# A macaron block (mixture of experts, selective scan, mixture of experts): replicas of the scan laid out side by side per channel, DRAM-backed broadcast loads, the scan section moved from tiles 74 to 664 to tiles 66 to 672, shared experts' tiles first, and a rearranged start

### Which function is being tuned?

```python
x = x + 0.5 * ffn(layernorm(x))      # layer 0
x = x + mixer(layernorm(x))
x = x + 0.5 * ffn(layernorm(x))      # layer 1

# ffn: 64 experts of inner size 88, top 8 of 64 within 4 of 8 groups; shared expert of inner size 176
scores = sigmoid(x @ gate_w.T); ...; rw = normalised top-8 scores * 2.5
out = sum_e rw[:, e] * mlp_e(x) + mlp_shared(x)       # mlp: silu(x @ g.T) * (x @ u.T) @ d.T

# mixer: D = 128 channels, N = 64 states, 1024 steps per sequence
left, right = split(x @ W_up + b_up)
x = silu(causal_conv3(left) + conv_b)
delta = softplus(x @ W_delta + b_delta); Bm = x @ W_B + b_B; Cm = x @ W_C + b_C
h[d, n] = exp(delta[d] * A[d, n]) * h[d, n] + delta[d] * Bm[n] * x[d]      # step by step in time
y[d] = sum_n h[d, n] * Cm[n]
out = ((y + D_skip * x) * silu(right)) @ W_down + b_down
```

### What does the change do?

1. On the 128 partitions of a replica group the order becomes channel-major (channel, then its 4 states) instead of state-major. `delta` and `delta * x` are first stored to DRAM (four stores each per block), then loaded by one DMA of 1 MB each, whose source repeats 32 rows of 2048 numbers four times; a macro's C rows come by one DMA (four rows repeated 32 times, the repeat outermost). The constants for spreading B, for A and for the fold are permuted to match. SyncE's queue takes a macro's C rows ahead of a block's stores and replicas.
2. The 128 macros span the slots 66 to 672. The first block's mixer steps are put into slots 49 to 62, and routing of job 2 is spread by hand.
3. The two tiles of the shared expert, which don't need routing weights, are the first of each job instead of the last; in the down products the late tiles shift, and `ROWS_OUT` may come two slots later.
4. Start: the first high halves of the weights and the low half of the tokens are made on VectorE instead of ScalarE and GpSimd, the logits of job 0 get a bank and a wait of their own, its routing is laid in eight parts over slots 0 to 7, and `keep_warm` adds 32 matmuls of zeros (7, 2, 6, 7 and, in slot 7, 10) into a bank that nothing reads then.
5. On GpSimd the Newton step of the layer norm comes before the second `term`; on VectorE `low_halves` comes after the steps of the slot.

```diff
@@ -28,11 +28,13 @@
...
+SHARED_TILES, MERGED = 2, 1
...
 HIGHS = {2: 2, 4: 3, 5: 4, **{QUAD * (c - 3): c for c in range(5, QUADS)}}
-LOWS = {1: 1, 5: 2, 6: 3, **{QUAD * (c - 2): c for c in range(4, QUADS)}}
+LOWS = {1: 1, 7: 2, 9: 3, 11: 4, 13: 5, **{QUAD * (c - 2): c for c in range(6, QUADS)}}
...
@@ -51,7 +53,7 @@
...
 MACROS = NBLK * SETS
-FIRST_SLOT, LAST_SLOT = 74, 664
+FIRST_SLOT, LAST_SLOT = 66, 672
...
@@ -68,8 +70,7 @@
...
-EXTRA = {"first job": 11, "first block": 54, "first decays": 64, "last job": LAST_SLOT + 9}
-GAPS = sorted([*range(16, 54, 5), *range(58, FIRST_SLOT, 4), *map(macro_start, range(MACROS))])
+EXTRA = {"first job": 13, "first block": 52, "first decays": 60, "last job": LAST_SLOT + 9}
...
@@ -122,8 +123,9 @@
...
 LAST_PARTS = ((0, 7), (7, 13), (13, 16), (16, 18), (18, 23))
-ROUTED = {0: 5}
-for _slot, _part in enumerate(LAST_PARTS):
+FIRST_PARTS = ((3, 7), (7, 9), (9, 12), (12, 14), (14, 17), (17, 18), (18, 20), (20, 23))
+ROUTED = {0: 7}
+for _slot, _part in enumerate(FIRST_PARTS):
...
@@ -131,14 +133,14 @@
...
     if not _last:
-        ROUTED[_j] = next(s for s in range(_j * TILES - 4, 0, -1) if s not in TAKEN and
+        ROUTED[_j] = next(s for s in range(_j * TILES - 2, 0, -1) if s not in TAKEN and
...
         TAKEN.add(put(PREPARE, ROUTED[_j], _j, ROWS_OUT))
-    _at = max(SPLITS[_j - 1] + 3, ROUTED[_j - 1] - 10, 7, MIXED_AT[_blk] + 2 if _layer else 0)
+    _at = max(SPLITS[_j - 1] + 3, ROUTED[_j - 1] - 10, 9, MIXED_AT[_blk] + 2 if _layer else 0)
...
     _exp = put(PREPARE, exponentials_at(max(_at + 1, ROUTED[_j - 1] - 2)), _j, RSTD)
-    SCORED[_j] = put(PREPARE, _exp + 3, _j, TANH)
+    SCORED[_j] = put(PREPARE, _exp + (3 if _j > 2 else 4), _j, TANH)
...
@@ -148,10 +150,11 @@
...
 LN_MEAN, LN_VAR, LN_RSTD, LN_SPREAD, LEFT, RIGHT, TAP, CONV, CONV_X, DELTA, BC, EXPS = range(12)
+MIXED_STEPS = []
...
     if _n == 0:
-        _steps = {LN_MEAN: 50, LN_VAR: 52, LN_RSTD: EXTRA["first block"], LN_SPREAD: 56, LEFT: 58, RIGHT: 58, TAP: 58,
-                  CONV: 59, CONV_X: 60, DELTA: 62, BC: 62, EXPS: EXTRA["first decays"]}
+        _steps = {LN_MEAN: 49, LN_VAR: 50, LN_RSTD: EXTRA["first block"], LN_SPREAD: 54, LEFT: 55, RIGHT: 55, TAP: 55,
+                  CONV: 56, CONV_X: 57, DELTA: 58, EXPS: EXTRA["first decays"], BC: 62}
...
@@ -207,13 +211,14 @@
...
     elif _j == 2:
-        _laid = [(SCORED[2] + 3 + 3 * k, *_part) for k, _part in enumerate(
+        _laid = [(_slot, *_part) for _slot, _part in zip(
+            (57, 59, 61, 63, 64, 65, 68, 70),
...
         put(PREPARE, _at, _j, ROUTE, *_part, not all(k in NO_PORT for k in range(*_part)))
-    assert _laid[-1][0] < ROUTED[_j] < _j * TILES - 2
+    assert _laid[-1][0] < ROUTED[_j] < _j * TILES
...
@@ -221,8 +226,8 @@
...
     if slot <= 11:
-        return {6: (0,), 7: (1,), 8: (2, 3), 9: (4,), 10: (5, 6), 11: (7, 8)}.get(slot, ())
-    late = {3: (), 4: (0,), 5: (1, 2)}
+        return {3: (0,), 4: (1,), 8: (2,), 9: (3, 4), 10: (5, 6), 11: (7, 8)}.get(slot, ())
+    late = {3: (), 4: (), 5: (0,), 6: (1, 2), 7: (3, 4)}
...
@@ -256,6 +261,9 @@
...
         rep = [[part(WAYS * (D_RING + U_RING), 2 * WAYS * n + k) for k in range(2 * WAYS)] for n in range(2)]
+        rep_delta, rep_dx = [[arena[:, (WAYS * (D_RING + U_RING) + 2 * WAYS * n + k) * BLK:
+                                    (WAYS * (D_RING + U_RING) + 2 * WAYS * n + k + WAYS) * BLK] for n in range(2)]
+                             for k in (0, WAYS)]
...
@@ -300,6 +308,8 @@
...
+        delta_rows, dx_rows = [nc.dram_tensor(name, [NBLK, CH, WAYS * BLK], F32).ap() for name in ("delta_rows", "dx_rows")]
...
@@ -351,8 +364,10 @@
...
         def job_products(j, step):
+            if j == 0 and step == SCALE:
+                product(("logits", 0), s_lst, 1)
             for at, name, read, count in ((MEAN, "mean", s_sq, j + 1),
-                                          (VAR, "var", s_lst, j + 1),
+                                          (VAR, "var", s_lst if j else s_v, j + 1),
...
@@ -431,18 +446,16 @@
...
+                for ready, rows, source, stored in ((s_dl, delta_rows, m_sq, s_dlst), (s_dx, dx_rows, m_cent, s_dxst)):
+                    sp.wait_ge(ready, n + 1)
+                    for c in range(WAYS):
+                        sp.dma_start(rows[n][:, c * BLK:(c + 1) * BLK], source[c * CH:(c + 1) * CH, :]).then_inc(stored, 16)
...
                     sp.wait_ge(s_scan, WAYS * SETS * (n - 1))
-                sp.wait_ge(s_dl, n + 1)
-                for c in range(WAYS):
-                    for s in range(WAYS):
-                        sp.dma_start(rep[n % 2][c][s * CH:(s + 1) * CH, :], m_sq[c * CH:(c + 1) * CH, :])\
-                            .then_inc(s_rep[n % 2], 16)
-                sp.wait_ge(s_dx, n + 1)
-                for c in range(WAYS):
-                    for s in range(WAYS):
-                        sp.dma_start(rep[n % 2][WAYS + c][s * CH:(s + 1) * CH, :], m_cent[c * CH:(c + 1) * CH, :])\
-                            .then_inc(s_rep_x[n % 2][c], 16)
+                for rows, to, stored, done in ((delta_rows, rep_delta, s_dlst, s_rep), (dx_rows, rep_dx, s_dxst, s_rep_x)):
+                    sp.wait_ge(stored, 16 * WAYS * (n + 1))
+                    sp.dma_start(to[n % 2], rows[n].unsqueeze(1).broadcast_to([CH, WAYS, WAYS * BLK])).then_inc(done[n % 2], 16)
...
@@ -450,30 +463,27 @@
...
                     sp.wait_ge(s_bcst[n % 2], 16 * (n // 2 + 1))
-                for s in range(WAYS):
-                    row = STATE + WAYS * q + s
-                    sp.dma_start(c_row[u % C_RING][s * CH:(s + 1) * CH, :],
-                                 bc_rows[row:row + 1, n * BLK:(n + 1) * BLK].broadcast_to([CH, BLK]))\
-                        .then_inc(s_crow[u % C_RING], 16)
+                rows = bc_rows[STATE + WAYS * q:STATE + WAYS * (q + 1), n * BLK:(n + 1) * BLK]
+                sp.dma_start(c_row[u % C_RING], rows.unsqueeze(0).broadcast_to([CH, WAYS, BLK])).then_inc(s_crow[u % C_RING], 16)
...
-            store_bc(0)
-            replicate(0)
+            for step in sorted((BC, EXPS), key=lambda step: MIXED_STEPS[0][step]):
+                (store_bc if step == BC else replicate)(0)
...
             for m in range(MACROS):
-                n, k = m // SETS + 1, m % SETS
-                if n < NBLK:
-                    if k == 12:
-                        store_bc(n)
-                    if k == 14:
-                        replicate(n)
...
                     load_c_rows(m + C_RING - 1)
+                n = m // SETS + 1
+                if n < NBLK:
+                    if IN_MACRO[MIXED_STEPS[n][BC]][0] == m:
+                        store_bc(n)
+                    if IN_MACRO[MIXED_STEPS[n][EXPS]][0] == m:
+                        replicate(n)
...
@@ -505,6 +515,17 @@
...
+            def logit_products(dst):
+                for t in range(SUB):
+                    i = mm(dst[:, BLK // 2 + t * EXPERTS:BLK // 2 + (t + 1) * EXPERTS], cent[:, t * P:(t + 1) * P],
+                           gate_w_sb[:, :])
+                return i
...
+            def keep_warm(count):
...
+                for _ in range(count):
+                    mm(SPREAD, xh[:, 3 * BLK:3 * BLK + P], xh[:, 3 * BLK:4 * BLK])
...
@@ -512,10 +533,9 @@
...
                     pe.wait_ge(s_sq, j + 1)
-                    variance(dst, sq)
-                    for t in range(SUB):
-                        i = mm(dst[:, BLK // 2 + t * EXPERTS:BLK // 2 + (t + 1) * EXPERTS], cent[:, t * P:(t + 1) * P],
-                               gate_w_sb[:, :])
+                    i = variance(dst, sq)
+                    if j:
+                        i = logit_products(dst)
...
@@ -567,7 +587,7 @@
...
                     pe.wait_ge(s_xlo, j + 1)
-                for w, name, ready in ((wg, "g", s_g), (wu, "u", s_u))[0:2 if i < TILES - 1 else 1]:
+                for w, name, ready in ((wg, "g", s_g), (wu, "u", s_u))[0:2 if i != MERGED else 1]:
...
@@ -576,13 +596,13 @@
...
                 j, i = divmod(t, TILES)
-                if i < ROUTED_TILES:
+                if i >= SHARED_TILES:
...
                     pe.wait_ge(s_xadd, j)
-                rows = slice(0 if i < TILES - 1 else P // 2, P)
+                rows = slice(0 if i != MERGED else P // 2, P)
...
@@ -605,15 +625,25 @@
...
+            pe.wait_ge(s_zeros, 1)
+            keep_warm(7)
             pe.wait_ge(s_centre, 16)
+            prepare(0, MEAN)
+            keep_warm(2)
             pe.wait_ge(s_const, 2)
-            for step in FIRST_STEPS:
-                if step == VAR:
-                    pe.wait_ge(s_gate_w, 16 * 3)
-                prepare(0, step)
+            prepare(0, VAR)
+            pe.wait_ge(s_gate_w, 16 * 3)
+            dst = free_bank(("logits", 0))
+            pe.wait_ge(s_cent, 1)
+            logit_products(dst).then_inc(s_logits, 1)
+            keep_warm(6)
+            prepare(0, SCALE)
+            keep_warm(7)
...
                     gate_up(t)
```

(116 more changed lines are left out.)

### What did one profiled run look like?

The page is one execution under the profiler, slowest core; times in us unless marked ns, Lnnn a source line. Parts: engine busy times, 40 slices in busy tenths (PEclk is TensorE's granted clock), DMA queues, the critical chain, the costliest instruction groups (busy, mean ns, idle before and its releaser), DMA issues.

```text
span 2008.5 us, 25684 instructions
## 1 busy us (share of the span) xinstructions
PE 1916.1 (95%) x7888; PEld 816.3 (41%) x7888; DVE 1673.4 (83%) x2553; ACT 1241.0 (62%) x1867; POOL 1633.2 (81%) x1623
## 2 busy tenths in 40 slices
PE   7999899999999999999999999999999999999999
PEld 3444333444334443343434433444344334334444
DVE  4645898899999998899999999899998989997533
ACT  4435667666776676676766766666667666664322
POOL 3646788898888899888988999788898898988454
PEclk9999999999999999999999999999999999999999
DMA  6001110210020002100110012000200120010000
GB/s 244 0 1 35 40 22 22 60 31 19 22 61 27 21 22 56 40 22 16 45 50 22 22 33 57 27 22 22 67 23 16 32 64 27 22 32 6 1 6 6
DMA packets 43338, 68.46 MB, mean 34 GB/s; under 512 B 13632, under 2 KB 14400, under 8 KB 42816
## 3 DMA queue, kind: packets, MB, share of 16 engines
q1 hardware_dynamic: 43200, 66.82, 11.6%
HBM read 45.80 MB, written 4.19 MB: 25 GB/s over the span
## 4 chain that ended last, share of the span: by engine, by line
PE 40%; DVE 12%; issue 7%; POOL 5%; ACT 5%; SPq 3%; DMA 0%; DVEq 0%; ACTq 0%; POOLq 0%
PE bank L488 40%; DVE arena L949 3%; DVE bank L939 3%; POOL arena L1060 2%; DVE hid L920 2%; POOL hid L1049 2%; DVE route L836 2%; ACT arena L750 2%; SPq L444 2%; SPq L439 1%; ACT L783 1%; ACT silu_g L758 1%; SPq L455 0%; ACT L799 0%; DMA arena<-bc_rows 0%
## 5 line engine op out<-in xcount | busy, mean ns | idle before, releaser
L1049 POOL TENSOR_TENSOR hid<-hid,rw 128x512 f32<-128x512 f32 x704 | 895.8, 1285 | 167.6 <-DVE hid L920 127.1
L758 ACT ACTIVATE silu_g<-bank 128x512 f32<-128x512 f32 x736 | 426.7, 596 | 623.6 <-PE bank L488 620.5
L488 PE MATMUL bank<-hid,wd 128*128 128x512 f32 x1472 | 759.0, 599 | 15.6 <-DVE x L929 8.0
L1060 POOL TENSOR_TENSOR arena<-arena 128x512 f32<-128x512 f32 x512 | 653.1, 1277 | 114.5 <-DVE arena L949 41.6
L920 DVE SCALAR_TENSOR_TENSOR hid<-bank,silu_g 128x512 f32<-128x512 f32 x736 | 488.2, 680 | 253.5 <-PE bank L488 150.7
L488 PE MATMUL bank<-xh,wu_high 128*128 128x512 f16 x1440 | 431.0, 381 | 40.7 <-DVE hid L920 39.1
L488 PE MATMUL bank<-xh,wg_high 128*128 128x512 f16 x1472 | 442.0, 382 | 16.2 <-ACT silu_g L758 12.6
L939 DVE TENSOR_TENSOR bank<-bank,arena 128x512 f32<-128x512 f32 x512 | 354.7, 693 | 25.4 <-PE bank L488 19.1
L488 PEld LDWEIGHTS bank<-hid,wd 128*128 128x128 f32 x1472 | 271.5, 190 | 158.1 <-issue 53.3
L949 DVE TENSOR_TENSOR_SCAN arena<-arena,carry,bank 128x512 f32<-128x512 f32 x256 | 327.7, 1280 | 9.0
L750 ACT ACTIVATE arena<-arena,a_neg 128x512 f32<-128x512 f32 x512 | 327.4, 710 | 1.4
(11 more groups left out here) (102 smaller groups left out, 847.7 us busy)
## 6 DMA issues: line engine op xcount, KB each, us to landing
arena<-bc_rows SPq DMA_DIRECT2D x512, 64.0 KB, 2.0
arena<-m_sq SPq DMA_DIRECT2D x128, 64.0 KB, 2.0
arena<-m_cent SPq DMA_DIRECT2D x128, 64.0 KB, 2.0
arena<-weights_in SPq DMA_DIRECT2D x11, 512.0 KB, 11.3
wd<-wd_in SPq DMA_DIRECT2D x2, 1472.0 KB, 12.4
bc_rows<-bc_sb SPq DMA_DIRECT2D x8, 256.0 KB, 2.2
out<-x SPq DMA_DIRECT2D x8, 256.0 KB, 2.1
x<-x_in SPq DMA_DIRECT2D x1, 1792.0 KB, 20.0
```

The costliest lines, as they stand in the source:

```text
L488: return pe.matmul(dst, lhsT, rhs, start=start, stop=stop)
L758: act.activation(silu_g[to, t % S_RING * BLK:(t % S_RING + 1) * BLK], bank[of, at(("g", t)), :], ACT.Silu, scale=1.0 / WS).then_inc(s_silu, 1)
L1049: pool.tensor_tensor(h, h, rw[:, j % 2 * BLK:(j % 2 + 1) * BLK], ALU.mult).then_inc(s_hid, 1)
L1060: pool.tensor_tensor(s, s, c_row[u % C_RING], ALU.mult).then_inc(s_term, 1)
```

### How long did it take before?

| what | value |
|---|---|
| time, median of 3 runs | 2009.06 us (2008.72 to 2011.78) |
| profiled execution: its own time, its span | 2010.34 us, 2008.5 us |
| TensorE (PE) busy | 1916.1 us, 95% of the span |
| VectorE (DVE) busy | 1673.4 us, 83% |
| GpSimd (POOL) busy | 1633.2 us, 81% |
| ScalarE (ACT) busy | 1241.0 us, 62% |
| mean granted TensorE clock | 0.995 |
| largest single groups | `hidden` on GpSimd x704 at 1285 ns; down products x1472 at 599 ns; `term` on GpSimd x512 at 1277 ns; the scans on VectorE x512 at 1280 and 1220 ns |
| replica DMAs | `arena<-m_sq` x128, `arena<-m_cent` x128, `arena<-bc_rows` x512, 64 KB each, 2.0 us to landing |

### What did the forecast say?

The prediction took TensorE as the bound, with only its idle time to win. Its terms, -16 - 2 - 4 + 3 + 1 = -18 us, gave 1991 us, between 1970 and 2008.

### What happened to the run time?

The kernel now needs 0.89% less time.

The changed kernel takes 1991.2 us (median; 1988.43 to 1993.18) against 2008.89 us; the ratio is 0.9911, 95% interval 0.9898 to 0.9924, so 18 us less. The profiled execution has a span of 1988.7 us against 2008.5 us.

The account below looks back on a forecast made before the run.

Parts of the forecast that it names:

- What bounds the kernel: Whole span: TensorE sets the time and is idle only 92 us; the change removes no product, so only idle time can be won.
- 16 us from spreading the 128 macros over 606 slots and not 590: Scan stretch: 2.7% more TensorE work per macro to hide in saves 16 us, a quarter of the idle time.
- 2 us from the DMAs: Scan stretch: fewer, larger DMAs with C rows ahead of replicas cut GpSimd's 12.1 us of waits, 2 us on the path.
- The rival, late first replicas: First block: replicas through DRAM land late, tighter start and end stall TensorE 20 us, 2018 us; slower by over 0.2%: 0.07.
- Start: 4 us won and 3 us lost for the zeros: First 50 us: earlier splits and routing-free down products win about 4 of 14.8 us idle; 32 added matmuls lose 3 us.
- End: 1 us lost: Kernel's end: may lose 1 us, since the last block's mixer finishes eight slots later.

### Why was the prediction right in its total and wrong in its steps?

The prediction said 1991 us and the kernel takes 1991.2 us. The sum was right by luck: its largest term was ten times too large, and two others were too small. Of the gain of 18 us, about 10 us are won before slot 20, by a rearranged start and by TensorE at its full rate there. The other 7 us come from the new replica transfers and the longer window together: with both put back the kernel took 1997.21 us (ratio 0.9948 against 0.9911). The longer window for the scans, from which the prediction took nearly all, gives about 1.6 us by itself, and loses 9 us without the new transfers.

**What bounds the kernel: right.** TensorE was to stay the bound, with idle time as the only thing to win. It was idle 92.4 us before and is idle 70.4 us after; its time per gate product didn't move (382 and 381 ns). What idle time leaves out is the rate at the start, which won 2.8 us.

**16 us from spreading the 128 macros over 606 slots and not 590: mis-sized by ten.** With the window alone put back to slots 74 to 664 the kernel took 1991.88 us, ratio 0.9919 against 0.9911. Idle time of TensorE rose by only 3.0 us, its busy time fell by 1.5 us (13.8 us at half clock and not 20.5), and the end past slot 664 is 1.6 us shorter. The step assumed that idle time is a shortage of VectorE time spread evenly over the stretch. It is made of short waits of 0.9 us on average, most of them for the product and the silu, 46.4 us before and 45.7 us after; over the whole span of the changed kernel they are 43.9 us with the old window and 52.0 us with the new one. The longer window took away waits for inflows and layer norms instead, 12.6 us. That the waits for product and silu depend on the order of the work inside a macro, which 2.7% more length leaves as it is, fits this but wasn't tried.

**2 us from the DMAs: too small.** With the transfers small again and queued as before, the kernel took 5.3 us more at the old window and about 17 us more at the new one. The prediction named GpSimd's 12.1 us of waits for C rows, but not what lay behind them: SyncE's queue. A block's 32 replica transfers took 20.7 us to issue, and C rows stood behind them. With large replicas and only the C rows small, those waits stayed away and the kernel was as fast (ratio 0.9905), so it isn't the size of the C rows. What was not tried is large replicas in the old queue order, or small ones in the new; how much of it is the order stays open.

**The rival, late first replicas: right as a mechanism, and on the other side.** The fear was that replicas through DRAM land late when the first macro is at slot 66. VectorE waits 1.2 us for them. With the small transfers kept and the window moved, VectorE waited 10.2 us for them, TensorE 7.0 us behind that, and the kernel took 2006.34 us, no better than before the change (ratio 0.9994). The two parts depend on each other: by slot 80 that kernel is 8.2 us late, and it loses another 10.4 us in the stretch of the scans behind it.

**Start: 4 us won and 3 us lost for the zeros; measured 9.8 us won.** This is the other failed step, in sign for the zeros. The prediction counted idle time only and priced the 32 matmuls of zeros at 12 us of TensorE's time, 382 ns each. That is how long one takes, and the next starts before it has ended: the page has 1472 gate products busy for 442 us, 0.30 us each, and the trace has the 32 zeros at 9.3 us, 3.2 us of it the first seven at the low rate, and the ten in slot 7 at 2.3 us. Without the zeros the silu of slot 20 came 2.8 us later, as the eight variance products take 1.84 us and not 1.02 us, and each gate product 0.63 us and not 0.38 us: at 1.2 GHz and not at 2.4. So the zeros win, and even the ten in slot 7 cost only 0.6 us. The Trainium skill says in "TensorE: Matmul & The Clock Gate", section "What's actually happening", that TensorE starts at 1.2 GHz and goes to 2.4 after it has been busy; the durations here agree, 0.63 against 0.38 us for the same product.

The remaining 7.0 us are the rearrangement, as the kernel without zeros shows against the one before. It wins 3.3 us ahead of slot 0 and 5.8 us in slots 5 to 8, and gives 2.1 us back by slot 20. The first part is a shorter chain, read from the timelines and not undone by itself: the variance is used 2.4 us earlier even without the zeros, as it no longer waits for the logits, and the low half takes 0.69 us on VectorE and not 1.48 us on GpSimd. In slots 5 to 8 TensorE stood still 3.06 us for the routing of job 0 before, and 0.4 us after. With this routing back in five parts and its rows due in slot 5, and the ten zeros left out, slot 20 was 5.8 us late and the kernel took 1996.38 us (ratio 0.9942). TensorE waited 2.4 us for the routing there, and 4.5 us for low halves of the weights that were left in their new place, so the share of the routing isn't told apart from theirs.

**End: 1 us lost; measured 1.6 us.** From slot 664 on 171.16 us against 169.52 us, with the window as the only difference.

With scans at slots 74 to 664 and small DMAs the kernel took 1997.21 us (ratio 0.9948). It has all other parts of the change and is 10.1 us shorter than the kernel before by the medians on one chip, and 12.3 us by the two traces, of which 10.1 us lie before slot 20 and 12.2 us before slot 80. So the Newton step's new place, the place of the low halves and the shared tiles in later jobs win nothing that could be seen in the stretch of the scans. They weren't told apart; 2 us is about what one fall of the clock is worth (3.4 us at half rate, 1.7 us).

### What carries over to other kernels?

Where one engine has idle time in many pieces of about 1 us, first see what those waits are for: spreading the rest of the work over more of its time won 1.6 us here. Count what a queue takes to issue its transfers, not only what one takes to land: 32 transfers at 0.65 us each held up the C rows behind them, and moving the first consumer eight slots earlier lost 9 us while it was so. At the start, give TensorE something to do while it would wait, which won 2.8 us here, and put first the work that needs the fewest inputs. The price of many equal matmuls is the step from one start to the next, not the time of one.

### What did the runs show of the hardware?

- The rate of TensorE at the start can't be seen in the clock column. In the kernel before, the granted clock reads 1.00 over the first 17 us:

```profile
0.00:17.00 17.00, 7.79 (x26) 5.77 (x26) 1.87 (x3) 7.01 (x14) 1.62 (x12) 1.00 0.85 325
```

  Yet the eight variance products there take 1.84 us and not 1.02 us, and a gate product at 18.98 us takes 0.63 us, and 0.38 us later. Compare the durations of the same instruction. The Trainium skill warns in "TensorE: Matmul & The Clock Gate", section "Seeing it yourself", that the recorded clock events can be unreliable; here they begin only at 23.6 us, so the first stretch is missing.
- With zeros from 1.2 us on, the centring products at 4.15 us still took 1.98 us (2.07 us before), and the variance products at 6.97 us ran at the full rate.
- The granted clock fell behind stalls: in the kernel before for 3.4 us each time, first after the wait of 3.06 us for the routing, then four times after a wait of 2.1 to 2.9 us, and once more in the last 2 us of the kernel. With small transfers and the longer window it stayed down for 10.2 us, around a stall of 7.0 us in one piece.
- A microsecond at half clock costs a busy TensorE half a microsecond: float16 products of 128x512 start 0.43 us apart at 1.2 GHz (18.56, 18.98 and 19.41 us before) and 0.22 us apart at 2.4 (13.78, 13.99 and 14.21 us after). The kernels here spend 14 to 37 us there, the start left out, so two kernels that differ by 2 us can't be told apart by one trace.
